# Folding adapter A's columns into layer 2's weight tile in a two-layer adapter kernel, with three column parts in place of two

## The edit

From batch 1 on, `adapter_h` is gone. The tiles of W1's parts get 16 more columns on either side, into one of which GpSimd copies that batch's A parts, on the left for even batches and on the right for odd ones. `layer2` then goes over 1,040 columns in three parts (352, 344 and 344) instead of 1,024 in two, so that 18 matmuls a chunk stand in place of 13, and the banks hold y times W1 and h side by side in six banks. h now has its rows along the partitions: ScalarE copies it out of PSUM (`move_h`), TensorE transposes it (`turn_h`), and it is split as before. For the last chunk of a batch the parts that hold h are computed inside the next batch's first `layer1`, and all of `finish`, six matmuls now, stands behind `layer2`. Outputs of batches 1 to 7 are copied and stored in six pieces each instead of four. The order of the work on VectorE and ScalarE in each chunk is changed too, and x for the next batch is loaded and turned a chunk or two earlier. At the start, the coefficients and the ids are loaded by ScalarE's queue, the coefficients spread by VectorE and a transpose; the first mask goes ahead of the second half of x, W1's third chunk is loaded ahead of the loop, the bias is moved later, and GpSimd prepares W1's chunks 1 and 2 before the bias. Batch 0 keeps its two column halves and `adapter_h`.

```diff
-    units = [("w0", 0, 0, 0), ("w0", 0, 1, 1), ("x", 0, 0, 2), ("x", 1, 0, 3), ("x", 0, 1, 6), ("x", 1, 1, 7),
+    units = [("w0", 0, 0, 0), ("w0", 0, 1, 1), ("x", 0, 0, 2), ("x", 0, 1, 6), ("x", 1, 0, 3), ("x", 1, 1, 7),
...
+    WR = R + D + R
+    EDGES = (0, 352, 696, D + R)
+    ZB = ((0, 2, 3), (1, 6, 7))
...
     def l1_bank(n):
-        return L1B if 0 < n < KT else L1B + (n + 1) % 2
+        if n < KT:
+            return TB[0] if n == 0 else L1B
+        return L1B + n % 2
+
+    def z_cut(b, j):
+
+
+        g = j if b % 2 == 0 else 2 - j
+        lo, hi = EDGES[g], EDGES[g + 1]
+        if b % 2 == 0:
+            skip = R if j == 0 else 0
+            return slice(lo, hi), slice(skip, hi - lo), slice(lo + skip - R, hi - R), slice(0, R)
+        end = hi - R if j == 0 else hi
+        return slice(R + lo, R + hi), slice(0, end - lo), slice(lo, end), slice(hi - lo - R, hi - lo)
...
             load_w0(0)
-            sp.dma_start(cs[:, :], coeff.rearrange("(e b) -> e b", e=1).to_broadcast([P, NB])).then_inc(coeff_in, 16)
-            for st in range(ST):
-                sp.dma_start(xrows[:, st, :], x[0, st * P:(st + 1) * P, :]).then_inc(rows_in[st], 16)
+            sp.dma_start(xrows[:, 0, :], x[0, 0:P, :]).then_inc(rows_in[0], 16)
             load_mask(0)
+            sp.dma_start(xrows[:, 1, :], x[0, P:2 * P, :]).then_inc(rows_in[1], 16)
             sp.dma_start(b0row[:, :], b0.rearrange("(c p) -> c p", p=P)).then_inc(b0_in, 16)
             load_w0(1)
             load_mask(1)
-            sp.dma_start(id_row[:, :], ids.rearrange("(e b) -> e b", e=1)).then_inc(ids_in, 16)
-            sp.dma_start(b1raw[:, :], b1.rearrange("(e o) -> e o", e=1)).then_inc(b1_in, 16)
+            sp.wait_ge(ids_in, 16)
+            names = read_names(range(0, 4))
             load_w1(0)
             load_w0(2)
+            names += read_names(range(4, NB))
             load_mask(2)
             load_w1(1)
             load_a(range(0, 2))
             load_w0(3)
-            load_a(range(2, 4))
             load_mask(3)
-            load_a(range(4, 6))
+            load_a(range(2, 5))
+            load_w1(2)
+            load_a(range(5, NB))
             load_w0(4)
-            load_a(range(6, NB))
-            move_bias()
+            sp.dma_start(b1raw[:, :], b1.rearrange("(e o) -> e o", e=1)).then_inc(b1_in, 16)
...
                 if n + 5 < KT:
                     load_w0(n + 5)
-                if n + 2 < KT:
+                if 0 < n < KT - 2:
                     load_w1(n + 2)
                 if n == 1:
+                    move_bias()
...
                 if c == 0 and b > 0:
-                    for st in range(ST):
-                        for oh in range(2):
-                            store_z(b - 1, st, oh)
+                    for q in range(4 if b == 1 else 6):
+                        store_z(b - 1, q)
                     load_bt(b)
-                if c == 2 and 0 < b < NB - 1:
+                if c == 1 and 0 < b < NB - 1:
                     load_x(b + 1)
+            for q in range(6):
+                store_z(NB - 1, q)
...
+            def place_a(b):
+                if b == 1:
+                    pool.wait_ge(parts_lo, parted(number["a", 0, 1]))
+                elif b >= 3:
+                    pool.wait_ge(l2_done, KT * (b - 1))
+                slot = 0 if b % 2 == 0 else R + D
+                for part, row in enumerate((w1hi, w1lo)):
+                    nc.gpsimd.tensor_copy(row[:, :, slot:slot + R],
+                                          at[:, :, (2 * b + part) * R:(2 * b + part + 1) * R].bitcast(F32)).then_inc(a_placed, 1)
...
+            eye_w1(1)
+            eye_w0(3)
+            eye_w1(2)
             pool.wait_ge(b1_in, 16)
             nc.gpsimd.tensor_copy(b1hi[:, :], b1raw[:, :]).then_inc(bias_hi, 1)
             pool.wait_ge(bias_hi, 1)
             nc.gpsimd.tensor_tensor(b1lo[:, :], b1raw[:, :], b1hi[:, :].bitcast(F32), ALU.subtract).then_inc(bias_lo, 1)
-            eye_w1(1)
-            eye_w0(3)
-            eye_w1(2)
             eye_w0(4)
             eye_w1(3)
             eye_w0(5)
...
+            place_a(1)
+            place_a(2)
+            pool.wait_ge(z_done, sums_before(1))
+            nc.gpsimd.memset(ht[0:80, :].bitcast(F32), 0.0).then_inc(h_cleared, 1)
+            for b in range(3, NB):
+                place_a(b)
...
+            def move_h(b):
+                act.wait_ge(h_done, b + 1)
+                if b >= 2:
+                    act.wait_ge(h_turned, b - 1)
+                cut = z_cut(b, 0)[3]
+                nc.scalar.activation(h_row[:, :, :], ps[:, ZB[0][0]:ZB[1][0] + 1, cut],
+                                     ACT.Copy).then_inc(h_moved, 1)
+
+            def h_parts_hi(b):
+                act.wait_ge(h_turned, b)
+                act.wait_ge(h_cleared, 1)
+                act.wait_ge(z_done, sums_before(b))
+                nc.scalar.activation(ht[0:R, :], ps[0:R, l1_bank(KT * b + 9), 0:S], ACT.Copy).then_inc(h_hi, 1)
+                act.wait_ge(h_hi, h_hi_before(b) + 1)
+                nc.scalar.activation(ht[96:96 + R, :], ht[0:R, :].bitcast(F32), ACT.Copy).then_inc(h_hi, 1)
...
+            nc.vector.tensor_scalar(cs_rows[:, :], ht[0:NB, 0:P].bitcast(F32), cs_col[:, 0:1], None, ALU.mult).then_inc(coeff_spread, 1)
+            dve.wait_ge(coeff_turned, 1)
+            nc.vector.tensor_scalar(cs_twice[:, :], ps[:, L1B, 0:NB], 2.0, None, ALU.mult).then_inc(coeff_made, 1)
+            nc.vector.tensor_scalar(cs_minus[:, :], ps[:, L1B, 0:NB], -1.0, None, ALU.mult).then_inc(coeff_made, 1)
             dve.wait_ge(coeff_made, 2)
+            make_w(0)
             first_rows_lo(0, 0)
-            make_w(0)
+            first_rows_lo(0, 1)
+            chunk_lo(0)
             first_rows_lo(1, 0)
-            chunk_lo(0)
-            first_rows_lo(0, 1)
+            make_w(1)
             first_rows_lo(1, 1)
-            make_w(1)
             dve.wait_ge(b0_turned, 1)
             nc.vector.tensor_copy(b0col[:, :], ps[:, L1B, 0:KT]).then_inc(b0_moved, 1)
             chunk_lo(1)
...
             for n in range(KT, NS):
                 b, c = divmod(n, KT)
                 if n == KT:
-                    make_w(n + 1)
                     chunk_lo(n + 1)
-                elif KT + 1 < n < NS - 2:
+                if c == 0 and b >= 2:
+                    h_parts_lo(b - 1)
+                make_y(n)
+                if n == KT:
+                    first_h_parts_lo()
+                if n + 2 < NS:
                     make_w(n + 2)
-                if c in (5, 7) and b + 1 < NB:
-                    rows_lo(b + 1, 1 - (c - 5) // 2)
-                if KT + 1 < n < NS - 2:
+                y_parts_lo(n)
+                if c in (3, 5) and b + 1 < NB:
+                    turn_rows(b + 1, 1 - (c - 3) // 2)
+                if c in (4, 6) and b + 1 < NB:
+                    rows_lo(b + 1, 1 - (c - 4) // 2)
+                if n == KT:
+                    first_move_z(0)
+                    first_move_z(1)
+                elif c == 0:
+                    for q in (1, 3, 5):
+                        move_z(b - 1, q)
+                if n + 2 < NS:
                     chunk_lo(n + 2)
-                make_y(n)
-                if c == 0:
-                    h_parts_lo(b - 1)
-                y_parts_lo(n)
-                if c == 0:
-                    move_z(b - 1, 0)
-                    move_z(b - 1, 1)
-                if KT <= n < KT + 2:
-                    make_w(n + 2)
-                    chunk_lo(n + 2)
-                if c in (4, 6) and b + 1 < NB:
-                    turn_rows(b + 1, 1 - (c - 4) // 2)
             h_parts_lo(NB - 1)
-            move_z(NB - 1, 0)
-            move_z(NB - 1, 1)
+            for q in (1, 3, 5):
+                move_z(NB - 1, q)
...
+            def layer2(n, st, j):
+                b, c = divmod(n, KT)
+                q = 3 * st + j
...
+                cols = z_cut(b, j)[0]
+                dst = ps[:, ZB[st][j], 0:cols.stop - cols.start]
+                hi = yhl[:, n % 2, st * P:(st + 1) * P]
+                lo = yhl[:, n % 2, S + st * P:S + (st + 1) * P]
+                nc.tensor.matmul(dst, hi, w1hi[:, c, cols], start=(c == 0), stop=False, skip_group_check=True)
+                nc.tensor.matmul(dst, hi, w1lo[:, c, cols], start=False, stop=False, skip_group_check=True)
+                op = nc.tensor.matmul(dst, lo, w1hi[:, c, cols], start=False, stop=(c == KT - 1), skip_group_check=True)
+                if q == 5:
+                    op.then_inc(l2_done, 1)
+                if c == KT - 1 and q == 3:
+                    op.then_inc(h_done, 1)
+
+            def turn_h(b):
+                pe.wait_ge(h_moved, b)
+                for st in range(ST):
+                    op = nc.tensor.transpose(ps[0:R, l1_bank(KT * b + 9), st * P:(st + 1) * P], h_row[:, st, :], ident[:, :])
+                op.then_inc(h_turned, 1)
...
+            for n in range(KT + 1, NS + 1):
```

(208 more changed lines are left out.)

77 lines of the change are left out of this document (33 added, 44 removed).

## What the kernel has to compute

```python
# layer 0, for x [8, 256, 1024]; int32 mask [8, 1024, 1024]; coeff [8]
output = einsum('bsi,oi->bso', x, W0) + b0
sign = (2 * mask - 1)
x = x + output + einsum('bsi,bio->bso', x, sign) * coeff[:, None, None]
# layer 1, adapters picked by ids [8] out of 32, rank 16
result = einsum('bsd,od->bso', x, W1) + b1
h = einsum('bsd,brd->bsr', x, lora_A[ids])
result = result + einsum('bsr,bor->bso', h, lora_B[ids])
out = x + result
```

## The kernel as it stood

| what | us |
|---|---|
| time, median of 3 runs (lowest, highest) | 425.44 (425.17, 426.44) |
| the profiled execution's own time | 424.32 |
| its span in the profile | 422.5 |
| PE busy | 406.3 (96%) |
| PEld (weight loads, overlap PE) | 339.3 (80%) |
| DVE busy | 287.0 (68%) |
| ACT busy | 183.4 (43%) |
| POOL busy | 19.3 (5%) |
| mean granted TensorE clock | 0.996 |

### Its profile

One profiled execution on the slowest core, in us unless ns is written; L12 is line 12 of the kernel. 1 busy time (PEld: TensorE's weight loads), 2 busy tenths in 40 slices (PEclk: granted clock), 3 DMA queues, 4 the chain that ended last, 5 costly groups with the idle time before them and its releaser, 6 DMA issues.

```text
span 422.5 us, 5428 instructions
## 1 busy us (share of the span) xinstructions
PE 406.3 (96%) x2049; PEld 339.3 (80%) x2049; DVE 287.0 (68%) x335; ACT 183.4 (43%) x287; POOL 19.3 (5%) x28
## 2 busy tenths in 40 slices
PE   4897999999998999999999999999999999999996
PEld 3786888788886888888888888888888888888884
DVE  0775778766877658866777658876777658876512
ACT  2553576543435334353435334353435334353312
POOL 2521131000000000000000000000000000000000
PEclk9998999999999999999999999999999999999999
DMA  7989986379430993159630993159730992146002
GB/s 214 312 224 319 267 209 140 98 171 250 115 99 13 241 221 113 50 130 231 175 101 18 242 234 92 51 131 227 178 99 25 237 239 86 50 126 161 2 0 99
DMA packets 91741, 63.28 MB, mean 150 GB/s; under 512 B 3515, under 2 KB 85443, under 8 KB 91716
## 3 DMA queue, kind: packets, MB, share of 16 engines
q1 hardware_dynamic: 91716, 62.95, 59.5%
HBM read 51.39 MB, written 8.39 MB: 141 GB/s over the span
## 4 chain that ended last, share of the span: by engine, by line
PE 80%; DVE 10%; ACT 4%; DMA 3%; issue 1%; SPq 0%; POOL 0%; ACTq 0%
PE ps L658 24%; PE ps L687 12%; PE ps L686 12%; PE ps L688 12%; PE ps L660 12%; DVE wm L507 3%; DVE wlo L514 3%; PE ps L668 3%; ACT whi L365 3%; PE ps L636 3%; DMA wm<-in_mask_Bx4096x_ik_dram 2%; PE ps L698 2%; DMA w1raw<-_L_cond_base_weight_dram 1%; DVE xt L484 1%; ACT yhl L398 1%
## 5 line engine op out<-in xcount | busy, mean ns | idle before, releaser
L658 PE MATMUL ps<-xhl,whi 128*128 128x512 f32 x512 | 185.2, 400 | 0.7 <-DVE w1lo L479 0.4
L660 PE MATMUL ps<-xhl,wlo 128*128 128x256 f32 x512 | 143.7, 281 | 0.0
L514 DVE SCALAR_TENSOR_TENSOR wlo<-wm,cs_minus,whi 128x1024 fp32r<-128x1024 f32 x64 | 82.5, 1289 | 58.5 <-ACT whi L365 58.0
L658 PEld LDWEIGHTS ps<-xhl,whi 128*128 128x128 f32 x512 | 96.5, 189 | 24.6 <-DVE wlo L514 1.4
L365 ACT ACTIVATE whi<-wm,cs_minus 128x1024 fp32r<-128x1024 f32 x64 | 73.7, 1151 | 82.9 <-DVE wm L507 81.4
L686 PE MATMUL ps<-w1hi,yhl 128*128 128x512 f32 x256 | 102.1, 399 | 0.0
L687 PE MATMUL ps<-w1lo,yhl 128*128 128x512 f32 x256 | 101.0, 394 | 0.0
L688 PE MATMUL ps<-w1hi,yhl 128*128 128x512 f32 x256 | 100.8, 394 | 0.0
L660 PEld LDWEIGHTS ps<-xhl,wlo 128*128 128x128 f32 x512 | 96.9, 189 | 2.3
L507 DVE SCALAR_TENSOR_TENSOR wm<-wm,cs_twice,w0t 128x1024 f32<-128x1024 int32 x64 | 81.8, 1278 | 6.3 <-ACT w0t L346 5.5
L688 PEld LDWEIGHTS ps<-w1hi,yhl 128*128 128x128 f32 x256 | 48.3, 189 | 10.8
(11 more groups left out here) (47 smaller groups left out, 162.8 us busy)
## 6 DMA issues: line engine op xcount, KB each, us to landing
wm<-in_mask_Bx4096x_ik_dram SPq DMA_DIRECT2D x64, 512.0 KB, 5.7
out_dram<-zst SPq DMA_DIRECT2D x32, 256.0 KB, 2.5
xraw<-in_x_dram SPq DMA_DIRECT2D x28, 256.0 KB, 6.8
w0raw<-in_L_cond_W_dram SPq DMA_DIRECT2D x8, 512.0 KB, 6.7
w1raw<-_L_cond_base_weight_dram SPq DMA_DIRECT2D x8, 512.0 KB, 6.8
bt<-bhl SPq DMA_DIRECT2D x48, 64.0 KB, 2.9
xrows<-in_x_dram SPq DMA_DIRECT2D x2, 512.0 KB, 6.8
abraw<-in_L_cond_lora_A_w_dram SPq DMA_DIRECT2D x8, 64.0 KB, 4.0
```

Of the source, the lines that this page charges most:

```text
L514: nc.vector.scalar_tensor_tensor(wlo[:, s, :, :], wm[:, n % MS, :].rearrange("p (k o) -> p k o", k=KT), cs_minus[:, b:b + 1], whi[:, s, :, ...
L658: nc.tensor.matmul(ps[:, bank, :], whi[:, s, k, :], xhl[:, b % 2, k, :], start=(k == 0), stop=False, skip_group_check=True)
L660: op = nc.tensor.matmul(ps[:, bank, 0:S], wlo[:, s, k, :], xhl[:, b % 2, k, 0:S], start=False, stop=(k == KT - 1), skip_group_check=True)
```

## Timing with the edit

Change in run time: -3.4%.

The changed kernel takes 411.36 us (411.09 to 411.76) against 425.89 us before on the same chip: ratio 0.966, 95% interval [0.964, 0.968]. That is 14.5 us less by the medians and 13.2 us less by the two profiled executions (424.32 and 411.09 us, spans of 422.5 and 409.3). The traces are compared by their spans.

A forecast was written before the change was run, and what follows sets the result against it. Behind batch 0 TensorE was taken to bound the kernel. The terms summed as 425.4 - 5.5 + 1.5 - 4.5 + 0.7 = 417.6 us; 417.5 us was predicted, 8 times in 10 between 413.5 and 422.

The forecast's parts named there:

- the fold net of what it gives back: Layer 2 with the adapter: about -5.5 us over 56 chunks, with 1.5 us given back over seven batches.
- batch 0 and the wait at batch 1's end: Start-up and its seam: earlier load and new orders take most of TensorE's waits, -4.5 us with the clock, least sure.
- TensorE bounds the steady part, so what leaves it leaves the time.: Behind batch 0: TensorE busy 249.99 of 250 us, so a removed matmul saves its time, 0.201 us on average.
- The fold saves 0.10 us a chunk, 5.5 us in all, by 0.417 ns a column and 15 ns a matmul.: Layer 2 with the adapter: 13 matmuls and 2.97 us a chunk become 18 and 2.87 us; about -5.5 us.
- Transposes and finishes give back 0.2 us a batch.: Batch finishes: two transposes and two more finishing matmuls cost about 0.2 us a batch, 1.5 us over seven.
- The wait on h at batch 1's end goes.: End of batch 1: new orders take most of TensorE's 1.6 us wait for h, within the -4.5 us term.
- The wait on W1's third chunk goes with its earlier load, and the clock with it.: Batch 0: earlier load takes most of the 2.7 us wait and the 0.86 clock, within the -4.5 us term.
- The end costs 0.7 us for six stores behind all of layer 2.: Kernel's end: six stores of 0.45 us each behind all of layer 2, +0.7 us.
- The strongest other side, new waits at the seams, 430 us.: Seven seams: VectorE's new order makes TensorE wait some 2 us at each, 430 us; chance of slower 0.05.

## Review

### Why the prediction missed: right sign, each gain too small

The kernel became 14.5 us faster (425.9 to 411.4 us), where 417.5 us with a range from 413.5 to 422 was predicted. The main cause is the fold of the adapter's A into layer 2: it takes TensorE 7.2 us less from chunk 8 to chunk 63 (325.6 us in a kernel with everything but the fold, 318.4 us with it), about half of the gain. (The two kernels' times, 420.5 and 411.4 us, lie 9.1 us apart, but 3.4 us of that are in batch 0, where they differ in more than the fold.) The rest is the order of work on VectorE and ScalarE, 3.0 us, and batch 0, 4.0 us; the end costs 0.9 us. -7.2 - 3.0 - 4.0 + 0.9 = -13.3 us, the difference of the spans but for rounding; the medians differ by 1.3 us more, as the profiled execution of the kernel before was a short one (424.3 us, median 425.9).

Set against the forecast's terms: the fold net of what it gives back was put at -4.0 us and is -7.2; batch 0 and the wait at batch 1's end were put at -4.5 us together and are -7.0 with all that the new order gave; the end was put at +0.7 us and is +0.9. The fold's 3.2 us alone would have made the forecast 414.4 us, still in its range; with the other 2.5 us and the end it would have been 412.1.

- *TensorE bounds the steady part, so what leaves it leaves the time.* Right: it is busy for all of 240 us after the change too, and the new order alone left a steady chunk at 5.80 us, the fold made it 5.65.
- *The fold saves 0.10 us a chunk, 5.5 us in all, by 0.417 ns a column and 15 ns a matmul.* This is the step that failed: the term was mis-sized. A chunk saves 0.15 us, about 8.4 us over 56 chunks, 2.9 us more than forecast. With 64 columns more in 12 matmuls a chunk it took 0.36 us more, 0.47 ns a column; with 8 more matmuls on the same columns it took 0.08 us more, 10 ns each. By these, 416 columns less and five matmuls more are -0.20 + 0.05 = -0.15 us a chunk; measured from start to start, layer 2 with the adapter went from 2.99 to 2.85 us. The two widths in the rows before already gave (0.23 - 0.11) / 256 = 0.47 ns a column and next to nothing fixed; the forecast wrote 0.45, then added up with 0.417 and 15 ns. That pair meets the mean matmul and the 512-wide one, but puts the 256-wide one at 0.12 us, not 0.11, and it makes narrowing look of little worth and splitting dear. The Trainium skill, "TensorE: Matmul & The Clock Gate", section "Back-to-back issue gap", gives columns over 2.4 GHz plus 2.5 ns for an isolated matmul at full clock, 216 ns for 512, and about 131 ns for 512 in a sustained stream of weight loads and matmuls; this trace, such a stream, has 231 ns for 512 and 158 for 344 at a granted clock of 1.00, and the trace decides.
- *Transposes and finishes give back 0.2 us a batch.* Right: between the kernel with everything but the fold and the changed one, the first chunk of a batch went from 6.7 to 6.8 us while its layer 2 saved 0.15, so 0.2 to 0.25 us each. Net, the fold is -7.2 us where -4.0 was forecast.
- *The wait on h at batch 1's end goes.* Right in mechanism: ScalarE's split of h stood in its queue behind a weight chunk for which it waited 1.69 us on VectorE, and in the new order it does not. The batch's first chunk behind it went from 8.70 to 6.73 us. The order gave about 1 us more than that, mostly in the first chunk of each later batch.
- *The wait on W1's third chunk goes with its earlier load, and the clock with it.* The outcome came, the reason fell: chunk 8 starts 4.0 us earlier, but moving this load alone saved nothing (426.3 against 425.7 us). Behind the wait on W1 stood one on B: B lands at about 43 us in either kernel, and only TensorE's delay had hidden it. In the changed kernel B lands at 40.2 us, is sorted by 41.2 and needed at 41.4. Putting the one load back there cost 4.9 us, because GpSimd makes the bias behind W1's third chunk, SyncE waits for the bias ahead of B's loads, and TensorE then waits 3.8 us for B.
- *Not in the forecast:* 0.6 us at the end of batch 0. Layer 1 of chunk 8 used a PSUM bank from which VectorE had first to take W1's last turned part (0.76 us from the matmul before to its first); with another bank chunk 7 takes 6.63 us instead of 7.20.
- *The end costs 0.7 us for six stores behind all of layer 2.* Right: 0.9 us, of which 0.7 lie behind the last matmul.
- *The strongest other side, new waits at the seams, 430 us.* It did not happen: the new order took waits away there.

What stays open: of batch 0's 4.0 us, 0.6 came with the load queue and GpSimd's order put on the kernel before, and 0.6 with the bank. The other 2.8 us go with what was left out of that run for batch 0 (the coefficients' load on ScalarE's queue, the first mask ahead of the second half of x, the order in which the first rows and weights are turned and split, one clearing less on GpSimd), with an interplay of these, or with chance in how long single loads take to issue; B's loads went out 1.8 us later there. None was tried alone. Why a column takes 0.43 to 0.47 ns at a granted clock of 1.00 is not shown either.

### What to carry to other kernels

Price matmuls by two numbers from the trace, the slope between two widths and what is left at zero width, and do not put a nominal clock in place of the slope. Before counting a start-up wait as a gain, look up when the next thing needed lands: if it lands just as TensorE gets there, the wait only moves, and what pays is the queue as a whole. Running everything but the main edit separates its share from that of the re-ordering that came with it.

### What the runs showed of the hardware

- From the start of a 256-wide product between two wide ones to the next start it is 0.117 us, of a 344-wide one 0.158, of a 352-wide one 0.161, of a 408-wide one 0.187 and of a 512-wide one 0.230 to 0.235 us, each with a weight load of 189 ns of its own (overlapping) and at clock 1.00.
- A small load issued behind large ones can land late: with their load issued by SyncE behind two of x, two of W0 and two masks, the ids could be read 8.1 us after it; with the load on ScalarE's queue at 1.35 us they were read without a wait at 5.1 us, 3.7 us after it. The Trainium skill, "DMA: Bandwidth & Descriptors", section "Issuing engines are not separate DMA queues", says that loads of all issuing engines run on the same 16 DMA engines and that a second issuer saves only issue time, usually little; here it let four of the eight names be read before W1's first load and the rest before its second, and the same reads with the ids on SyncE's queue held that queue for 4.4 us.
- Between 30 and 50 us, each kernel in which TensorE waited 2.7 us or more had a lower granted clock in that stretch of 10 us: 0.86 with a wait of 2.7 us, 0.66 with 3.5, and 0.83 with 3.8 and with 4.6, a part of the stretch standing at the lower of the two levels, 1.2 GHz; with waits of 1.8 and 1.1 us (at 41 and 53 us) it stayed at 1.00. The wait alone does not tell: around 15 us the clock was also lower in five of the nine profiled executions (0.66 from 15 to 20 us with W1's third load moved alone), behind waits of 1 to 2 us, and at 1.00 in the other four, with waits like them.
